# A fused vision-text block on eight cores: late projection stores moved into the attention block, weights turned by DMA, first head group split by two engines

## Chip, cores and metric

The kernel is one program on all 8 cores of one Trainium2 chip. The batch has 4 items; two cores share each item. The time is the device time in microseconds (us) of the slowest core, and smaller is better. The engines are called TensorE (PE, matmuls), VectorE (DVE), ScalarE (ACT), GpSimd (POOL) and SyncE (SP, which here only issues DMAs).

## What is computed

The reference embeds an image and a text and sends the 709 tokens of width 256 through two layers. Cut to what matters here:

```python
h = concat([tok_ref(x, ...), txt_ref(x_txt, ...)])          # 1 + 196 + 512 tokens
h = h + L0_attn(layernorm(h))        # 32 query heads of width 16, 8 key and value heads, causal
h = h + L0_ffn(layernorm(h))         # gate, up, down: ternary weights
h = h + L1_attn(layernorm(h))
h = h + L1_ffn(layernorm(h))         # w1, w2: ternary weights

# L0_attn
qkv = x @ Wqkv
q = qkv[..., :2 * Hx].reshape(Bx, 2 * NQ, Sx, HD)           # a reshape, not a transpose of heads
scores = einsum('bhqd,bhkd->bhqk', q, k) / sqrt(HD)
aw = softmax(where(causal, scores, -inf))

# the five feed-forward weights
scale = 1.0 / clip(mean(abs(w)), 1e-05)
wq = clip(round(w * scale), -1.0, 1.0) / scale
```

Because `q` is a reshape of the flat projection, a head group reads its rows from scratch in DRAM: every core stores its projections there and loads them back group by group.

## The kernel before

The program is a row of blocks. Each block gives every engine its own list of instructions, and all five engines meet at a barrier between two blocks. The order of the work is written out by hand; semaphores set who waits for whom.

**The embedding block** (`stage_embed`) builds the tokens `h`, loads the five feed-forward weights into `front.w` and takes the mean of their absolute values.

**The projection block** (`stage_qkv`) handles six token tiles of 128 tokens. For a tile, PE turns the normed tokens (`ps_x`), ACT copies them to `xT`, PE projects them to `ps_q` (512 columns) and `ps_kv` (256), ACT copies out the queries and DVE the keys and values into `o`. Between the tiles ACT rounds one weight (`round_up`), DVE clips it in two instructions (L825, L827) into the bf16 tile `tern`, PE turns it by 16 transposes into `ps_w` (`turn_weights`, L896), and ACT and DVE copy one half each into `gateT`, `upT`, `w1T`, `downT` or `w2T` (L849, L830). SP stores each tile with three DMAs (L791 to L793); after tiles 0 and 1 it waits until they have landed and loads head groups 0 and 1 (`load_group`, six DMAs). POOL waits for group 0 and cuts its queries and keys into three bf16 parts each (`split`, twelve instructions, L223 to L239), which stand side by side in `raw_stack`.

**The heads block** (`stage_heads`) does the first attention in 8 groups of 4 query heads and one key head. Every engine but PE begins by waiting until all stores have landed (`s_stored`). For group 0 PE turns the key and the four queries itself (`turn_k`, `turn_q`); DVE (`k_out`, L1142) and ACT (`q_out`, L1032) copy them out. For groups 1 to 7, SP turns the stack by six DMA transposes each (`turn_group`, L964), after POOL's split of the group and, from group 2 on, after PE's scores of group g-2 (`s_B`). PE computes scores twice: once for the row maxima (psA, read by DVE), once for the exponentials (psB, read by ACT). At the end of its list SP loads the second attention's weights (`load_attn1`) and waits for them.

## Time and profile before

| | |
|---|---|
| time, median of 3 runs | 492.93 us (492.76 to 519.74) |
| profiled execution, its time | 488.18 us |
| its span on the slowest core (core 1) | 486.3 us (the cores: 478.0 to 486.3) |
| busy PE / DVE / ACT / POOL | 387.1 / 341.0 / 288.1 / 182.0 us |
| instructions on that core | 8995 |

The span runs from the first to the last instruction of a core; what lies around it is the difference of 1.9 us to the time of the same execution. The busy shares are means over blocks with different limits, so a change in one block is read from the rows of that block. One of the three runs, at 519.74 us, lies far above the other two, which are 0.2 us apart.

### The profile page before, as it was taken

What the parts mean: (1) busy time and instruction counts of PE and PEld (TensorE: products, weight loads), DVE (VectorE), ACT (ScalarE), POOL (GpSimd) and SP (SyncE); (2) the same over time, 40 slices, a digit from 0 to 9 for tenths busy, and PEclk for the clock granted to TensorE, in tenths of its full rate; (3) what the DMA queues carried; (4) which work ended last, traced back from release to release, by engine and by line L of the source; (5) the groups of instructions that cost most, each with busy time, mean ns of one, the idle gap of its engine ahead of it and who ended that gap; (6) DMA issues with size and microseconds to landing.
All of it is one profiled execution on the core that took longest, in us unless ns stands there. A gap on an engine that the chain in (4) does not pass through costs nothing. (4 is left out here: it accounts for less than half of the span.)

```text
span 486.3 us, 8995 instructions; the slowest of 8 cores (478.0 to 486.3 us)
## 1 busy us (share of the span) xinstructions
PE 387.1 (80%) x3071; PEld 242.2 (50%) x3071; DVE 341.0 (70%) x1140; ACT 288.1 (59%) x573; POOL 182.0 (37%) x312
## 2 busy tenths in 40 slices
PE   0794695979898898998866757499999999996345
PEld 0483363534343444444444424387777777764114
DVE  3657595899887977977123798866666656664794
ACT  1356583587867867867621578436554665556384
POOL 7100238648548457403340144423333533321010
PEclk9965698599999999999977799799999999999655
DMA  8991046467655215279003210100000000000000
GB/s 180 267 263 13 9 89 160 68 78 108 91 39 82 51 35 82 41 154 193 3 1 121 75 56 1 54 1 1 1 2 1 2 1 1 1 1 1 1 1 32
DMA packets 94191, 28.70 MB, mean 59 GB/s; under 512 B 82163, under 2 KB 91786, under 8 KB 94146
## 3 DMA queue, kind: packets, MB, share of 16 engines
q1 hardware_dynamic: 92874, 26.65, 27.4%
q10 hardware_dynamic: 1272, 1.48, 1.4%
q8 instruction: 24, 0.39, 0.3%
q14 instruction: 21, 0.17, 0.1%
HBM read 17.76 MB, written 3.48 MB: 44 GB/s over the span
## 5 line engine op out<-in xcount | busy, mean ns | idle before, releaser
L1063 ACT ACTIVATE heads_e<-heads_psB 128x512 f32<-128x512 f32 (+3 forms) x160 | 86.1, 560 | 30.8 <-PE heads_psB L1244 29.3
L2149 ACT ACTIVATE attn_e<-attn_masked_scores,attn_negm 128x709 f32<-128x709 f32 (+5 forms) x96 | 58.5, 611 | 50.2 <-DVE attn_negm L2197 50.2
L2197 DVE CUSTOM_DVE_ANT_0 attn_masked_scores<-attn_psS,attn_mask 128x709 f32<-128x709 f32 (+5 forms) x96 | 49.3, 559 | 23.8 <-PE attn_psS L2293 13.9
L1244 PE MATMUL heads_psB<-heads_qkT 98*128 98x197 bf16 (+2 forms) x320 | 56.2, 266 | 11.7 <-ACT heads_e L1063 9.8
L1124 DVE CUSTOM_DVE_ANT_0 heads_masked<-heads_psA,raw_mask 128x454 bf16<-128x454 f32 (+3 forms) x128 | 50.3, 424 | 16.6 <-PE heads_psA L1233 16.4
L1233 PE MATMUL heads_psA<-heads_qkT 96*128 96x454 bf16 (+6 forms) x256 | 56.4, 304 | 3.1 <-DMA heads_qkT<-raw_stack 1.1
L1261 PE MATMUL heads_psO<-heads_e,heads_v 128*32 128x197 f32 (+5 forms) x640 | 50.1, 370 | 0.9 <-POOL heads_e L1009 0.9
L1119 DVE TENSOR_REDUCE heads_mpart<-heads_psA 128x1 f32<-128x512 f32 x64 | 41.5, 651 | 3.6 <-PE heads_psA L1233 3.3
L1244 PEld LDWEIGHTS heads_psB<-heads_qkT 98*128 98x128 bf16 x320 | 26.1, 98 | 34.2 <-ACT heads_qkT L1036 17.3
L1009 POOL TENSOR_SCALAR_AFFINE_SELECT heads_e<-heads_e 128x512 f32<-128x512 f32 (+1 forms) x48 | 27.3, 607 | 35.2 <-ACT heads_e L1063 35.2
L1233 PEld LDWEIGHTS heads_psA<-heads_qkT 96*128 96x128 bf16 (+1 forms) x256 | 19.9, 103 | 32.3 <-DVE heads_mpart L1119 13.1
L1942 POOL TENSOR_TENSOR attn_q_rest<-raw_raw,attn_q_upper 128x710 fp32r<-128x710 f32 x7 | 11.8, 1691 | 39.0 <-DVE attn_q_upper L1937 39.0
L1036 ACT ACTIVATE heads_qkT<-heads_psM 2x710 bf16<-2x710 bf16 x32 | 24.2, 755 | 2.8 <-PE heads_psM L1203 1.9
L1124 DVE CUSTOM_DVE_ANT_0 heads_masked<-heads_psA,raw_mask,heads_mpart 128x128 bf16<-128x128 f32 x64 | 24.4, 381 | 0.0
L1261 PEld LDWEIGHTS heads_psO<-heads_e,heads_v 128*32 128x32 f32 x640 | 16.9, 108 | 14.3 <-issue 11.1
L2329 PE MATMUL attn_psP<-all_wv,raw_raw 128*128 128x128 f32 x192 | 23.5, 279 | 0.0
L2329 PEld LDWEIGHTS attn_psP<-all_wv,raw_raw 128*128 128x128 f32 x192 | 22.1, 192 | 2.5 <-ACT raw_raw L2157 2.2
L2293 PE MATMUL attn_psS<-raw_raw 64*128 64x454 f32 (+3 forms) x128 | 20.3, 413 | 1.7 <-DVE attn_negm L2197 1.7
L995 POOL TENSOR_TENSOR all_att<-heads_w 128x128 f32<-128x128 f32 (+1 forms) x16 | 6.2, 388 | 38.6 <-DVE heads_w L1155 38.6
L2341 PE MATMUL attn_psO<-attn_e,attn_vp 128*64 128x355 f32 (+5 forms) x168 | 18.7, 342 | 0.0
L2149 ACT ACTIVATION_READ_ACCUMULATOR attn_e<-attn_masked_scores,attn_negm 128x1 f32 (+1 forms) x96 | 17.9, 187 | 0.0
L223 POOL TENSOR_TENSOR raw_stack<-raw_raw,raw_zero 128x480 bf16<-128x480 f32 x8 | 8.7, 1092 | 19.2 <-DMA raw_raw<-v_scratch 15.3
(414 smaller groups left out, 927.4 us busy)
## 6 DMA issues: line engine op xcount, KB each, us to landing
front_w<-in_L_ffn_w SPq DMA_DIRECT2D x2, 1024.0 KB, 15.7
q_scratch<-qkv_o SPq DMA_DIRECT2D x6, 256.0 KB, 2.1
raw_raw<-q_scratch SPq DMA_DIRECT2D x32, 48.0 KB, 2.7
front_w<-in_L_ffn_w_gate SPq DMA_DIRECT2D x1, 1024.0 KB, 15.0
front_w<-in_L_ffn_w_up SPq DMA_DIRECT2D x1, 1024.0 KB, 17.4
front_w<-in_L_ffn_w_down SPq DMA_DIRECT2D x1, 1024.0 KB, 16.5
all_wq<-in_L_attn_Wq SPq DMA_DIRECT2D x2, 512.0 KB, 8.4
all_wk<-in_L_attn_Wk SPq DMA_DIRECT2D x2, 512.0 KB, 7.5
```

What stands on the lines that cost most here:

```text
L1009: pool.affine_select(out=block, in_=block, compare_op=ALU.is_ge, fill=0.0, base=0, pattern=[[0, QH], [1, min(P, cols)]], channel_multiplie ...
L1036: act.activation(qT[96:98, n // QH % 2, n % QH, 0:T + 1], psMb[96:98, 0:T + 1], ACT.Copy).then_inc(s_mT, 1)
L1063: act.activation(e[:, s, r, B_AT[u]:B_AT[u] + B_COLS[u]], psB[:, (r + u) % 2, 0:B_COLS[u]], ACT.Exp, scale=HD ** -0.5).then_inc(s_exp, 1)
L1119: last = dve.tensor_reduce(far, scores, AX.X, ALU.max, negate=True)
L1124: last = dve.tensor_tensor_reduce(masked[0:rows, M_AT[i]:M_AT[i] + cols], scores, mask[0:rows, end - cols:end], -1.0, far if k0 else 3e38, ...
L1233: last = pe.matmul(psA[0:rows, bank, at:at + cols], qT[0:96, s, r, Q_AT[i]:Q_AT[i] + rows], kT[0:96, s, k0:k0 + cols], start=True, stop=True)
L1244: last = pe.matmul(psB[:, (r + u) % 2, at:at + cols], kT[0:ST, s, j * P:(j + 1) * P], qT[0:ST, s, r, q0:q0 + cols], start=True, stop=True)
L1261: last = pe.matmul(psO[32 * r:32 * r + 32, bank, c0:c0 + cols], v[:, s, j, :], e[:, s, r, at:at + cols], start=(j == 0), stop=final)
L2149: act.activation(e[0:rows, s, hh, E_AT[j]:E_AT[j] + w], masked[0:rows, u % 4, 0:w], ACT.Exp, bias=negm[0:rows, s, u:u + 1], scale=-1.0, ac ...
L2197: dve.tensor_tensor_reduce(masked[0:rows, u % 4, 0:w], psS[0:rows, b0:b0 + w], mask[0:rows, K_AT[j]:K_AT[j] + w], -1.0, 3e38, ALU.add, ALU ...
L2293: last = pe.matmul(psS[0:rows, at[hh]:at[hh] + 2 * Q_OWN[j]], kk[dims[hh], s, keys], q[dims[hh], s, :].rearrange("p (two n) -> p two n", t ...
L2329: last = pe.matmul(psP[:, t * P:(t + 1) * P], xT[:, c, t * P:(t + 1) * P], w_pair(wv, c, m), start=(c == 0), stop=(c == DC - 1))
```

## The change

1. The first three tiles' projections are stored in the projection block; the stores of tiles 3 to 5 are now the first DMAs of the heads block. POOL, ACT and DVE no longer begin that block with a wait for all stores; SP still does, before it loads group 2, and ACT does at group 1.
2. ACT runs one exponential on a dummy at the start of the heads block, which puts the load of the exponentials' table there.
3. PE no longer turns the feed-forward weights, and ACT and DVE no longer copy them out. DVE's last clip writes them in another order of 128-column pieces; five DMA transposes of 16 pieces each turn them, behind the transposes of groups 4 to 7 in SP's list. The clipped weights lie in the room of the second attention's weights, so `load_attn1` waits for the five transposes.
4. Group 0 is split by ACT (six activations) and POOL (six instructions) instead of POOL alone, and it begins when the queries and the key of the group are there; the values have a semaphore of their own.

```diff
@@ RawHeads: the split of group 0
+    def first_upper(self, act):
+        x, _, part, _, _, both = self.first_tiles()
+        act.wait_ge(self.s_raw[0], 80)
+        act.wait_ge(self.s_init, 3)
+        act.activation(part(both, 0), x, ACT.Copy).then_inc(self.s_first, 1)
+
+    def first_middle(self, act):
+        _, (t1, t2), part, q, kk, both = self.first_tiles()
+        act.wait_ge(self.s_step, 1)
+        act.activation(part(both, 3), t1, ACT.Copy).then_inc(self.s_first, 1)
+        act.wait_ge(self.s_first, 2)
+        act.activation(part(q, 2), part(q, 3), ACT.Copy).then_inc(self.s_first, 1)
+        act.activation(part(kk, 1), part(kk, 3), ACT.Copy).then_inc(self.s_first, 1)
+        act.wait_ge(self.s_step, 2)
+        act.activation(part(q, 5), t2[:, :, q, :], ACT.Copy).then_inc(self.s_first, 1)
+        act.activation(part(kk, 4), t2[:, :, kk, :], ACT.Copy).then_inc(self.s_first, 1)
+
+    def first_rests(self, pool):
+        x, (t1, t2), part, q, kk, both = self.first_tiles()
+        pool.wait_ge(self.s_raw[0], 80)
+        pool.wait_ge(self.s_first, 1)
+        pool.tensor_tensor(t1, x, part(both, 0), ALU.subtract).then_inc(self.s_step, 1)
+        pool.tensor_copy(part(q, 4), part(q, 0))
+        pool.wait_ge(self.s_step, 1)
+        pool.wait_ge(self.s_first, 2)
+        pool.tensor_tensor(t2, t1, part(both, 3), ALU.subtract).then_inc(self.s_step, 1)
+        pool.tensor_copy(part(q, 1), part(q, 0))
+        pool.tensor_copy(part(kk, 2), part(kk, 0)).then_inc(self.s_step, 2)
+        pool.wait_ge(self.s_first, 6)
+        pool.tensor_copy(part(kk, 5), part(kk, 0)).then_inc(self.s_split, 1)
...
@@ stage_qkv
-                for t in range(TILES):
+                for t in range(STORED_TILES):
...
-                heads.split(pool, 0, heads.s_step)
+                heads.first_rests(pool)
...
-                        dve.tensor_scalar(tern[order[t]][:, :, :], w[order[t]][:, :, :], -1.0, None, ALU.max).then_inc(s_tern, 1)
-                    for n in jobs_after(t)[1:2]:
-                        dve.wait_ge(s_wt, n + 1)
-                        dve.tensor_copy(jobs[n][2], ps_w[:, n % 2, :]).then_inc(s_wev[1], 1)
+                        dve.tensor_scalar(front.blocks[order[t]], w[order[t]][:, :, :].rearrange("p c (kc n) -> p c kc n", n=P), -1.0, None, ALU.max).then_inc(s_tern, 1)
...
-                    for n in jobs_after(t)[0:1]:
-                        weights_out(n)
+                    if t == 3:
+                        heads.first_upper(act)
+                    if t == 4:
+                        heads.first_middle(act)
...
-                    for n in jobs_after(t):
-                        turn_weights(n)
@@ stage_heads
+                def turn_weight(n):
+                    i = FFN_WEIGHTS[n]
+                    dst = (k.gateT, k.upT, k.downT, k.w1T, k.w2T)[n]
+                    size = FC * D // 2
+                    sp.dma_start_transpose(out=dst[:, :, :].rearrange("p a n -> p (a n)").rearrange("p (b n) -> p b n", n=P),
+                                           in_=k.room[:, (i - 1) * size:i * size].bitcast(BF16)).then_inc(k.s_wT, 16)
+
+                for t in range(STORED_TILES, TILES):
+                    front.store_tile(sp, t)
                 sp.wait_ge(front.s_stored, 48 * TILES)
...
                 for g in range(4, NG):
                     turn_group(g)
+                    turn_weight(g - 4)
+                turn_weight(4)
+                sp.wait_ge(k.s_wT, 16 * len(FFN_WEIGHTS))
                 k.load_attn1(sp)
...
-                act.wait_ge(front.s_stored, 48 * TILES)
+                act.activation(lt[:, 6:7], k.epsc[:, 0:1], ACT.Exp)
```

How the order of instructions changes is shown at three places. The first is SP's list around the end of the projection block, before: `qkv_o` holds the projections, `raw_raw` the loaded groups, and the branches are the blocks' ends.

```order
L793 DMA v_scratch<-qkv_o 128x128
L791 DMA q_scratch<-qkv_o 128x512 [waits qkv_kv_out,qkv_q_out]
L792 DMA k_scratch<-qkv_o 128x128
L793 DMA v_scratch<-qkv_o 128x128
L783 UNCONDITIONAL_BRANCH
L955 UNCONDITIONAL_BRANCH [waits barrier_Pool_Activation_PE_DVE_SP_release]
L200 DMA raw_raw<-q_scratch 128x6x16 [waits raw_projections_stored]
L200 DMA raw_raw<-q_scratch 128x6x16 x3
```

The same place now:

```order
L214 DMA v_scratch<-qkv_o 128x128
L829 UNCONDITIONAL_BRANCH
L982 UNCONDITIONAL_BRANCH [waits barrier_Pool_Activation_PE_DVE_SP_release]
L214 DMA q_scratch<-qkv_o 128x512
L214 DMA k_scratch<-qkv_o 128x128
L214 DMA v_scratch<-qkv_o 128x128
L214 DMA q_scratch<-qkv_o 128x512
L214 DMA k_scratch<-qkv_o 128x128
L214 DMA v_scratch<-qkv_o 128x128
L214 DMA q_scratch<-qkv_o 128x512
L214 DMA k_scratch<-qkv_o 128x128
L214 DMA v_scratch<-qkv_o 128x128
```

Nine stores moved from in front of the barrier to behind it; the load of group 2 still follows the last store.

The second place is ACT's list in the projection block from the fourth tile on, before:

```order
L858 ACTIVATE qkv_o<-qkv_ps_q 128x512 [waits qkv_projected]
L849 ACTIVATE all_w1T<-qkv_ps_w 128x1024 [waits qkv_weights_turned]
L840 ACTIVATE qkv_xT<-qkv_ps_x 128x256 [waits qkv_projected,qkv_turned]
L858 ACTIVATE qkv_o<-qkv_ps_q 128x512 [waits qkv_projected]
L849 ACTIVATE all_downT<-qkv_ps_w 128x1024 [waits qkv_weights_turned]
L858 ACTIVATE qkv_o<-qkv_ps_q 128x512 [waits qkv_projected]
L849 ACTIVATE all_w2T<-qkv_ps_w 128x1024 [waits qkv_weights_turned]
```

The same place now, with the waits for POOL's steps (`raw_split_step`):

```order
L894 ACTIVATE qkv_o<-qkv_ps_q 128x512 [waits qkv_projected]
L233 ACTIVATE raw_stack<-raw_raw 128x30x16 [waits raw_constants,raw_loaded0]
L880 ACTIVATE qkv_xT<-qkv_ps_x 128x256 [waits qkv_projected,qkv_turned]
L894 ACTIVATE qkv_o<-qkv_ps_q 128x512 [waits qkv_projected]
L239 ACTIVATE raw_stack<-raw_rest 128x30x16 [waits raw_split_step]
L241 ACTIVATE raw_stack<-raw_stack 128x6x4x16 [waits raw_first_parts]
L242 ACTIVATE raw_stack<-raw_stack 128x6x16
L244 ACTIVATE raw_stack<-raw_rest 128x6x4x16 [waits raw_split_step]
L245 ACTIVATE raw_stack<-raw_rest 128x6x16
L894 ACTIVATE qkv_o<-qkv_ps_q 128x512 [waits qkv_projected]
```

The copies of turned weights are gone, and the last tile's copy of the queries stands behind six pieces of the split.

The third place is the end of SP's list in the heads block. Before, the last group's transposes were followed at once by `DMA all_wp<-in_L_attn_Wproj`. Now:

```order
L991 DMA_TRANSPOSE heads_qkT<-raw_stack 128x5x128 [waits heads_scoresB,raw_split]
L991 DMA_TRANSPOSE heads_qkT<-raw_stack 128x5x128 x5
L999 DMA_TRANSPOSE all_w1T<-all_attention_weights 128x16x128
L999 DMA_TRANSPOSE all_w2T<-all_attention_weights 128x16x128
L134 DMA all_attention_weights<-in_L_attn_Wproj 128x2x256 [waits all_ffn_weights_turned]
```

Two transposes of weights and a wait for all five came in front of the loads.

## Rows read from the trace of the kernel before

**Rows 1.** Timeline of SP's queue, 76 to 99 us: start, duration, line, DMAs.

```profile
76.32 0.46 SPq L793 DMA_DIRECT2D v_scratch<-qkv_o  x1
...
80.69 0.44 SPq L793 DMA_DIRECT2D v_scratch<-qkv_o  x1
82.39 2.13 SPq L200 DMA_DIRECT2D raw_raw<-q_scratch  x4
...
90.85 7.75 SPq L964 DMA_TRANSPOSE heads_qkT<-raw_stack  x6
```

**Rows 2.** Timeline of PE; in brackets the idle time before and its releaser.

```profile
77.62 1.29 PE L896 MATMUL qkv_ps_w<-all_ident,front_tern 128*128 128x128 bf16 x16 [0.17 <-DVE front_tern L827]
81.54 0.51 PE L1191 MATMUL heads_psM<-all_ident,raw_stack 128*98 128x128 bf16 x6 [2.62 <-PEq L783]
...
100.92 0.58 PE L1233 MATMUL heads_psA<-heads_qkT 96*128 96x512 bf16 x2 [0.27 <-DMA heads_qkT<-raw_stack]
```

**Rows 3.** Timeline of DVE from the first tile to the heads block.

```profile
59.06 0.42 DVE L820 COPY qkv_o<-qkv_ps_kv 128x256 f32<-128x256 f32 x1 [5.46 <-PE qkv_ps_kv L887]
...
62.12 0.41 DVE L820 COPY qkv_o<-qkv_ps_kv 128x256 f32<-128x256 f32 x1
...
75.56 2.00 DVE L827 TENSOR_SCALAR front_tern<-front_w 128x2048 bf16<-128x2048 f32 x1
...
82.43 0.07 DVE L1085 MEMSET heads_negm<- 128x12 f32 x1 [2.78 <-DMA v_scratch<-qkv_o]
...
82.60 0.56 DVE L1142 COPY heads_qkT<-heads_psM 98x768 bf16<-98x768 bf16 x1
...
102.31 0.68 DVE L1119 TENSOR_REDUCE heads_mpart<-heads_psA 128x1 f32<-128x512 f32 x1
```

**Rows 4.** Timeline of POOL: the first and last piece of group 0's split, group 1's.

```profile
68.31 1.84 POOL L223 TENSOR_TENSOR raw_stack<-raw_raw,raw_zero 128x480 bf16<-128x480 f32 x1 [15.30 <-DMA raw_raw<-v_scratch]
70.23 2.15 POOL L225 TENSOR_TENSOR raw_rest<-raw_raw,raw_stack 128x480 f32<-128x480 f32 x1
...
80.18 0.26 POOL L239 CAST raw_stack<-raw_rest 128x96 bf16<-128x96 f32 x1
...
83.35 0.98 POOL L223 TENSOR_TENSOR raw_stack<-raw_raw,raw_zero 128x480 bf16<-128x480 f32 x1
```

**Rows 5.** Timeline of ACT: a query copy, a weight copy, the table load.

```profile
69.87 0.60 ACT L858 ACTIVATE qkv_o<-qkv_ps_q 128x512 f32<-128x512 f32 x1
70.45 1.03 ACT L849 ACTIVATE all_w1T<-qkv_ps_w 128x1024 bf16<-128x1024 bf16 x1
...
92.86 1.28 ACT L1063 ACT_TABLE_LOAD   x1
```

**Rows 6.** DVE forms by line: busy us, mean ns.

```profile
L827 DVE TENSOR_SCALAR front_tern<-front_w 128x2048 bf16<-128x2048 f32 x5 | 7.7, 1536 | 0.2
...
L498 DVE TENSOR_SCALAR front_tern<-front_w 128x768 bf16<-128x768 f32 x2 | 1.5, 808 | 0.0
```

**Rows 7.** Windows: us, busy PE, PEld, DVE, ACT, POOL, granted PE clock, DMA share, GB/s.

```profile
81.00:87.00 6.00, 3.25 (x22) 2.22 (x23) 1.61 (x5) 1.42 (x2) 4.35 (x7) 0.59 0.51 83
...
91.00:99.00 8.00, 7.26 (x48) 3.88 (x47) 6.99 (x32) 6.67 (x11) 3.87 (x5) 0.70 0.56 112
```

**Rows 8.** POOL's first diagonal cut of two consecutive groups: one period apart.

```profile
165.85 3.41 POOL L1009 TENSOR_SCALAR_AFFINE_SELECT heads_e<-heads_e 128x512 f32<-128x512 f32 x6 [3.82 <-ACT heads_e L1063]
...
184.59 3.41 POOL L1009 TENSOR_SCALAR_AFFINE_SELECT heads_e<-heads_e 128x512 f32<-128x512 f32 x6 [3.83 <-ACT heads_e L1063]
```

**Rows 9.** End of the heads block: SP's queue, then POOL's last instruction.

```profile
230.12 0.90 SPq L134 DMA_DIRECT2D all_bk<-in_L_attn_bk  x1
...
248.92 0.32 POOL L995 TENSOR_TENSOR all_att<-heads_w 128x64 f32<-128x64 f32 x1 [0.81 <-DVE heads_w L1155]
```

**Rows 10.** DMA issues: KB each, median us from issue to landing.

```profile
all_wq<-in_L_attn_Wq SPq DMA_DIRECT2D x2, 512.0 KB, 8.4
...
heads_qkT<-raw_stack SPq DMA_TRANSPOSE x42, 2.7
```

More of the change, by code:

```diff
@@ L211, in constants, with first_tiles @@
         pool.wait_ge(self.s_init, 3)
+    def first_tiles(self):
+        part = lambda rows, i: self.stack[:, 0, :, rows, i * HD:(i + 1) * HD]
+        return self.raw[:, 0, :, 0:5, :], [self.rest[:, i, :, :, :] for i in range(2)], part, slice(0, 4), slice(4, 5), slice(0, 5)
+    def first_upper(self, act):
[26 more added lines that the diff above has]
+        pool.tensor_copy(part(kk, 5), part(kk, 0)).then_inc(self.s_split, 1)
     def split(self, eng, g, step):
@@ L254, in __init__ @@
         self.rows, self.cols = rows, cols
-        self.x = k.sb(ctx, "x", [P, HALF * PATCH], F32)
+        n_x, n_t = HALF * PATCH, FC * D // 2
+        self.x = k.room[:, 5 * n_t:5 * n_t + n_x]
         self.w = [k.sb(ctx, f"w{i}", [P, rows[i], cols[i]], F32) for i in range(6)]
-        self.tern = [k.sb(ctx, f"tern{i}", [P, rows[i], cols[i] + (P // 2 - PX_BLOCK if i == TOK else 0)], BF16) for i in range(6)]
+        self.tern = [k.sb(ctx, "tern0", [P, rows[TOK], cols[TOK] + P // 2 - PX_BLOCK], BF16)]
+        for i in FFN_WEIGHTS:
+            self.tern.append(k.room[:, (i - 1) * n_t:i * n_t].bitcast(BF16).rearrange("p (c n) -> p c n", c=rows[i]))
+        self.blocks = {i: k.room[:, (i - 1) * n_t:i * n_t].bitcast(BF16).rearrange("p (kc c n) -> p c kc n", c=rows[i], n=P) for i in FFN_WEIGHTS}
         self.asum = k.sb(ctx, "asum", [P, 6], F32)
@@ L767, in stage_qkv @@
         s_stored = heads.s_stored
+        heads.projections = o
         s_tot, s_unit, s_mag, s_min, s_tern = sem("totals_ready"), sem("unit_step"), sem("rounded"), sem("clipped_above"), sem("tern_ready")
-        s_wt, s_wev = sem("weights_turned"), [sem(f"weights_out{i}") for i in range(2)]
         order = [GATE, UP, W1, DOWN, W2]
-        jobs = []
-        for i, dst in ((GATE, k.gateT), (UP, k.upT), (W1, k.w1T)):
-            for kc in range(DC):
-                jobs.append((i, [(c, kc, c * P) for c in range(FC)], dst[:, kc, :]))
-        for i, dst in ((DOWN, k.downT), (W2, k.w2T)):
-            for half in range(2):
-                jobs.append((i, [(c, 4 * half + kc, kc * D + c * P) for kc in range(4) for c in range(DC)],
-                             dst[:, 4 * half:4 * half + 4, :].rearrange("p a c -> p (a c)")))
-        jobs_after = lambda t: range(2 * (t - 1), 2 * t) if t else range(0)
         with nc.Block() as block:
@@ L888, in project @@
                     last.then_inc(s_mm, 1)
-                def turn_weights(n):
-                    i, blocks, _ = jobs[n]
-                    pe.wait_ge(s_tern, order.index(i) + 1)
-                    if n >= 2:
-                        pe.wait_ge(s_wev[n % 2], n // 2)
-                    for row, col, at in blocks:
-                        last = pe.transpose(ps_w[:, n % 2, at:at + P], tern[i][:, row, col * P:(col + 1) * P], k.ident[:, :])
-                    last.then_inc(s_wt, 1)
                 turn(0)
@@ L1011, in period @@
                     if g < NG:
-                        pool.wait_ge(front.s_raw[g], 96)
+                        if g:
+                            pool.wait_ge(front.s_raw[g], 96)
+                        else:
+                            pool.wait_ge(front.s_v, 16)
                         if g >= 2:
@@ L1052, in period @@
                     s = g % 2
+                    if g == 1:
+                        act.wait_ge(front.s_stored, 48 * TILES)
                     if g >= 2:
```

38 lines of the change are left out of this document (20 added, 18 removed).

## The prediction

> **What bounds the kernel now.** I read the timelines of the five engines between 58 and 108 us side by side, since every part of the change acts there or behind it, and then SP's queue up to the end of the heads block. No engine is busy all the time there; what matters is who is last at the barrier between the projection block and the heads block, and what PE and DVE wait for behind it. That is SP. Its last store is issued at 80.69 and takes 0.44, so it ends at 81.13 [rows 1]. PE, idle for 2.62 us, begins the new block at 81.54, 0.41 later [rows 2]. DVE waits 2.78 us until that store has landed and starts `k_out` only at 82.60 [rows 3], and the four query turns of PE, DVE's maxima and the exponentials hang on `k_out`. POOL is the second latest: its split of group 0 starts at 68.31 and ends at 80.44 [rows 4]. PE's last weight turn ends at 78.91 [rows 2]. So stores, split and weight turns must all move if the barrier is to move, and the change touches all three.
>
> **Part 1, the stores.** SP's last instruction in front of the barrier is now tile 2's last store, which before ended at 76.32 + 0.46 = 76.78 [rows 1]. Nothing ahead of it is changed: tile 1's landing and group 1's loads precede it, and tile 2 was projected long before. SP reaches the barrier 81.13 - 76.78 = 4.35 us earlier. DVE's wait for the landing goes too: after the barrier PE turns the key from 76.78 + 0.41 = 77.19, takes 0.51, and DVE's copy can start at 77.75 instead of 82.60. That is **4.85 us**. The nine stores are issued behind the barrier: the three of a tile take 80.69 + 0.44 - 76.78 = 4.35 for nine, so they end near 81.5, land 1.7 later (80.69 to 82.39 before), and group 2's load starts near 82.7, 0.3 later than before [rows 1]. Its six DMAs stand in front of group 1's transposes, which could start at 82.7 + 4.3 = 87.0 instead of 90.85. POOL's split of group 1, 7.5 us long, starts near 78.3 instead of 83.35 [rows 4] and ends near 85.8, so SP's own queue is what is late next: 3.85 us ahead of before, not 4.85. PE waits for these transposes at 100.92, by 0.27 us [rows 2]. It will wait 1.3 us instead, but DVE took its next group of maxima only at 102.31 [rows 3], 1.4 us behind that wait's end, so the loss to the block is between 0 and 1.0 us; I take 0.1. The next transposes wait for PE's scores and follow the shift.
>
> **Part 2, the table.** The load takes 1.28 us just before the first exponential [rows 5]. Now it lies between the barrier and the first `q_out`, where ACT has nothing to do. On the path it was worth little: PE runs there at 0.59 and 0.70 of its clock and is busy 7.26 of 8 us [rows 7], and ACT's `q_out` between the exponentials waits for PE's turn, not for the table. I take 0.1, with 0 and 1.0 as ends (DVE idles 1.0 us in that window: 8.00 - 6.99).
>
> **Part 3, the weights.** Gone are 80 transposes on PE, five copies of 1.03 on ACT [rows 5] and five shorter ones on DVE. This earns nothing itself; it decides whether the others reach the barrier before SP. PE has no more than the projections and ends near 74. DVE's first tile round lasts from 59.06 to 62.12 [rows 3], 3.06 us without a weight copy in it: three such rounds end at 68.2. The five clips into bf16 took 7.7 us together, the last two 2.00 each [rows 3, 6], so the others (7.7 - 4.0) / 3 = 1.23; the last two rounds are 0.77 longer for it and lack 0.3 of norming: 3.6 each, to 75.4, and a copy to 75.8. That is 1.0 us ahead of SP.
> The clip now writes pieces of 128 columns in another order. The bounds for one are 1.23 (nothing changes) and the rate of the clip with scattered elements, 808 ns for 768 [rows 6], 2.15 us for 2048. I take the old durations, as the pieces are still contiguous runs. At 2.15 for all five the first three rounds take 0.92 more and the last two 0.15 more each: DVE would reach the barrier at 75.8 + 2.8 + 0.3 = 78.9, and 78.9 - 76.8 = 2.1 of the 4.85 us would be gone.
> What the trace shows for the five clips is 1.23 three times and 2.00 twice, all five with even outer sizes. The Trainium skill (VectorE: DVE Perf Modes, What auto-detection actually checks) says that a one-source operation in SBUF gets two results a cycle when the outermost non-unit sizes of source and destination are both even or equal; the new pieces keep that (8 or 2), so by this rule all five would take 1.23, DVE would end near 74.3, and the sum would be the same 4.85, with more room. The two rows of 2.00 do not agree with it, and the measured rows are what I use.
>
> The five DMA transposes come on SP. Six transposes of 5 pieces take 7.75 us [rows 1], 0.26 a piece, so 16 pieces take 4.2 us; the lower bound is one such DMA, 1.3 us, and the upper one the 8.4 us to landing of a plain DMA of the same 512 KB [rows 10]. I take 4.2, the same kind of work. A period of the heads block is 184.59 - 165.85 = 18.74 us [rows 8]; group transposes use 7.9 of it, 10.8 are free, so four hide. The last two and the wait for landing stand in front of `load_attn1`: it starts 2 x 4.2 + 2.7 = 11.1 us later [rows 10]. Its last DMA, issued at 230.12, landed near 232.8 before if it took the 2.7 of the transposes, and the block ended at 249.24 [rows 9, 10]: 16.4 us are free. Both ends move with the shift, so 5.3 remain and the price is nothing. It stays nothing until one transpose takes (16.4 - 2.7) / 2 = 6.9 us.
> For 512 KB this row-based price is 125 GB/s. The Trainium skill (Advanced Engine Details and Errata, X-Bar Transpose (TRN2)) expects 350 to 400 GB/s; by it, as an estimate, one weight would take 1.4 us, and the price is nothing either.
>
> **Part 4, the split of group 0.** Its key landed some 0.7 us before its values, near 67.6. ACT is free after tile 3's query copy, two weight copies earlier than 69.87 [rows 5], near 68. Then: upper part 0.6, POOL's rest 2.15 (its row under DVE's load, [rows 4]) to 70.8; ACT first needs tile 4's projection, so middle part from 71.7 to 72.3; POOL's second rest 2.1 to 74.4; ACT's last two copies 0.8 to 75.2; its copy of tile 5's queries 0.6 to 75.8, beside POOL's last 0.26. Before, POOL needed until 80.44. Behind ACT's waits are queued only its own pieces and tile 5's query copy, whose store is now behind the barrier. All this hides under SP's 76.78 by 1.0 us; with POOL's extra copy of 0.5 in the way, by 0.5.
>
> **Sum.** 4.85 (stores, with landing) + 0.1 (table) - 0.1 (group 1's transposes) = 4.85; PE will have idled some 3 us more before the key's turn and may find its clock already at the lower level (half, as the 0.59 that follows shows [rows 7]), where the 0.51 of the key's turn [rows 2] can at most double: -0.5 at worst, and I take -0.15. I take **4.7 us**. The profiled execution goes from 488.18 (span 486.3 and 1.9 around it) to 483.5. The timed median lies 4.75 above the profiled time; the shift is the same for it: 492.93 - 4.7 = **488.2 us**. Nothing behind the heads block is changed.
>
> **Rivals.**
> *A. Another engine is last at the barrier.* The rearranged clips at 2.15, or ACT and POOL taking turns more slowly than their rows, bring the barrier to 78.9: the gain is 4.7 - 2.1 = 2.6, the time 490.3 us. For it: only 1.0 us of room, and the two clips at 2.00. Against: the piece runs stay contiguous.
> *B. PE's clock does not shift with the work.* It was 0.59 from 81 to 87 and 0.70 from 91 to 99 us [rows 7], so the rise to the full clock lies in the second of these windows. If it comes when it came before and not 4.7 us earlier, DVE waits for PE some 4.7 us longer as it did there, for 1.0 of 8 us up to twice that share: 0.6 to 1.2, and as much again for ACT's part at worst, some 1.5 in all: 489.7.
> *C. The weight transposes come to bound the block's end.* This ends slower. One mechanism: a transpose of 16 pieces in one DMA takes far more than 16/5 of the five-piece one. It costs from 6.9 us each and eats the whole gain from (16.4 + 4.7 - 2.7) / 2 = 9.2. At 12 each the loads would end 2 x 12 + 2.7 - 16.4 = 10.3 after the heads' own end: +5.6, 498.5. Beyond 10.8 the group transposes would be late too. Against it: the upper bound of 8.4 would cost 3.1 and leave 1.6 of gain.
> *D. The heads block starts 5 us earlier and steadies faster,* the table and DVE's idle time paying in full: 5.8, 487.1.
>
> **Chances.** Forecast with D 0.70 (486.5 to 489.3), A 0.14, B 0.09, C 0.07. The range for 8 in 10 takes A and B in and leaves C: 485.5 to 491.8, with 1 us of spread of the medians at each end. What a measurement of this kernel can tell from no change is about 2%, 9.9 us: faster than 483.1 needs twice what any part holds, 0.03; slower than 502.8 needs C at 14 us a transpose ((16.4 + 4.7 + 9.9 - 2.7) / 2), with the group transposes late, 0.05; within, 0.92.
>
> **What would show it.** Right: SP's last store in front of the barrier near 76.8 and PE's first turn 0.4 behind, `k_out` near 77.8; ACT's and DVE's last instruction of the block by 76; the table load before 79; PE waiting near 1 us for group 1's transposes; the load of `all_wp` behind two weight transposes of some 4 us each and a landing; the heads block ending 4.7 us earlier and still by POOL. Wrong: clips over 2 us in the first three rounds, a weight transpose over 7 us, or a gap of all engines in front of the second attention's first block.

## The result, and the profile after

| | before | after |
|---|---|---|
| median of 20 runs each, on one chip | 492.85 us (487.85 to 523.58) | 488.26 us (484.37 to 493.02) |
| ratio after / before | | 0.9916, 95% interval 0.9895 to 0.9938 |
| profiled execution, its span | 488.18, 486.3 us (core 1) | 489.75, 488.0 us (core 4) |
| PE / DVE / ACT / POOL busy | 387.1 / 341.0 / 288.1 / 182.0 us | 384.7 / 337.7 / 285.9 / 177.6 us |

The change makes the kernel 4.1 us faster by the ratio (3.1 to 5.2); the prediction was 4.7 us and 488.2. In some executions, of whatever kernel, the cores of one die ran at a lower clock throughout (20.6 us a period in place of 18.74); the ratios leave such executions out, and the figures from traces leave out such cores. The two profiled executions differ the other way, so spans say nothing here: the cores begin this stretch at different times (53 to 61 us), because of the embedding block that the change doesn't touch, and core 4, the slowest after, begins last, at 60.74, and is one of the cores that wait below. All comparisons below are therefore made inside a trace, from DVE's copy of the first tile (59.06 in [rows 3], 60.74 below) to `k_out`, and to PE's first matmul of the block behind the heads. For 8 cores each, the means are:

| first tile copy to ... | before | after |
|---|---|---|
| `k_out` | 22.70 (22.35 to 23.54) | 18.62 (18.40 to 18.69) |
| PE's first instruction behind the heads block | 190.65 (190.0 to 191.5) | 188.60 (185.4 to 191.7) |

At `k_out` 4.1 us are there on average, 3.7 to 4.9 from the shortest such stretch before to the longest. Behind the heads block 2.05 are left on average, between a full 5.2 and less than nothing. Where the other half goes is the second question of this study.

**The barrier before, on the other cores.** [Rows 1] to [rows 5] and the prediction are read from core 1. There SP is last, 22.07 us behind the first tile's copy, and POOL has ended at 21.38. On the seven other cores it is the other way round: POOL ends its split 21.37 to 21.82 behind the copy and SP its last store 20.79 to 21.45. Core 6, whose first copy stands at 54.66, before:

```profile
75.02 0.44 SPq L793 DMA_DIRECT2D v_scratch<-qkv_o  x1
```

```profile
75.79 0.26 POOL L239 CAST raw_stack<-raw_rest 128x96 bf16<-128x96 f32 x1
76.39 0.51 PE L1191 MATMUL heads_psM<-all_ident,raw_stack 128*98 128x128 bf16 x6 [1.87 <-PEq L783]
77.01 0.56 DVE L1142 COPY heads_qkT<-heads_psM 98x768 bf16<-98x768 bf16 x1
```

POOL ends at 76.05, 0.59 behind SP, and PE's turn follows 0.34 later. So on most cores the split was the last piece in front of the barrier, and the stores the next.

**The barrier after.** DVE's timeline, core 4 (answers to [rows 3]):

```profile
60.74 0.42 DVE L863 COPY qkv_o<-qkv_ps_kv 128x256 f32<-128x256 f32 x1 [5.54 <-PE qkv_ps_kv L925]
...
62.66 1.23 DVE L870 TENSOR_SCALAR all_attention_weights<-front_w 128x2048 bf16<-128x2048 f32 x1
...
74.99 2.00 DVE L870 TENSOR_SCALAR all_attention_weights<-front_w 128x2048 bf16<-128x2048 f32 x1
76.91 0.41 DVE L863 COPY qkv_o<-qkv_ps_kv 128x256 f32<-128x256 f32 x1
...
79.43 0.56 DVE L1186 COPY heads_qkT<-heads_psM 98x768 bf16<-98x768 bf16 x1 [0.78 <-PE heads_psM L1235]
```

PE's, ACT's and POOL's around the barrier (answer to [rows 2, 5] and [rows 4]):

```profile
73.84 1.03 PE L925 MATMUL qkv_ps_kv<-front_wqkv,qkv_xT 128*128 128x256 f32 x4
78.47 0.85 PE L1235 MATMUL heads_psM<-all_ident,raw_stack 128*98 128x128 bf16 x6 [3.61 <-PEq L829]
```

```profile
76.54 0.58 ACT L894 ACTIVATE qkv_o<-qkv_ps_q 128x512 f32<-128x512 f32 x1
78.44 1.28 ACT L1088 ACT_TABLE_LOAD   x1 [1.32 <-PEq L829]
```

```profile
72.36 1.50 POOL L253 COPY raw_stack<-raw_stack 128x384 bf16<-128x384 bf16 x1
73.82 2.09 POOL L256 TENSOR_TENSOR raw_rest<-raw_rest,raw_stack 128x480 f32<-128x480 f32 x1
75.85 1.50 POOL L257 COPY raw_stack<-raw_stack 128x384 bf16<-128x384 bf16 x1
...
77.50 0.26 POOL L260 COPY raw_stack<-raw_stack 128x96 bf16<-128x96 bf16 x1
```

And SP's queue (answers to [rows 1]):

```profile
77.00 0.45 SPq L214 DMA_DIRECT2D v_scratch<-qkv_o  x1
78.43 0.32 SPq L214 DMA_DIRECT2D q_scratch<-qkv_o  x1
...
83.96 2.13 SPq L205 DMA_DIRECT2D raw_raw<-q_scratch  x4
...
88.19 7.92 SPq L991 DMA_TRANSPOSE heads_qkT<-raw_stack  x6
...
105.75 8.13 SPq L991 DMA_TRANSPOSE heads_qkT<-raw_stack  x6
```

The list ends at 77.12 for ACT, 77.32 for DVE, 77.45 for SP and 77.76 for POOL: four engines within 0.64 us. POOL is last by 0.31, since its two copies of 384 elements took 1.50 each beside DVE's clips, and not the 0.5 that was assumed for one. The clips take what they took in their old order: 1.23 three times, 2.00 twice. PE's first turn takes 0.85 in place of 0.51: the granted clock had fallen to half 2.4 us ahead of `k_out`.

**The heads block.** POOL's first cuts of two consecutive groups after, core 4, 21.90 us apart where a core without a wait has 17.8:

```profile
106.98 3.40 POOL L1048 TENSOR_SCALAR_AFFINE_SELECT heads_e<-heads_e 128x512 f32<-128x512 f32 x6 [7.50 <-ACT heads_e L1108]
128.88 3.41 POOL L1048 TENSOR_SCALAR_AFFINE_SELECT heads_e<-heads_e 128x512 f32<-128x512 f32 x6 [10.74 <-ACT heads_e L1108]
```

Between them PE waits for group 2's transposes:

```profile
115.06 0.34 PE L1288 MATMUL heads_psB<-heads_qkT 98*128 98x197 bf16 x2
117.77 0.84 PE L1277 MATMUL heads_psA<-heads_qkT 96*128 96x512 bf16 x2 [2.37 <-DMA heads_qkT<-raw_stack]
```

Windows of the same place (columns as in [rows 7]); the third figure from the right is the granted clock:

```profile
114.00:116.00 2.00, 1.40 (x21) 0.68 (x16) 0.93 (x8) 1.81 (x4) 1.92 (x3) 1.00 0.56 95
116.00:118.00 2.00, 0.23 (x1) 0.11 (x2) 0.00 (x0) 0.00 (x0) 2.00 (x7) 0.99 0.38 38
118.00:120.00 2.00, 2.00 (x12) 0.49 (x11) 1.38 (x4) 0.60 (x1) 0.14 (x1) 0.50 0.74 72
120.00:122.00 2.00, 2.00 (x16) 0.65 (x15) 0.75 (x3) 0.60 (x1) 0.00 (x0) 0.66 0.86 82
122.00:124.00 2.00, 1.88 (x25) 1.09 (x24) 1.53 (x11) 1.87 (x4) 0.00 (x0) 1.00 0.57 54
```

PE idles 2.4 us and then works for some 3 us at the lower of its two levels (1.2 of 2.4 GHz). A wait of 2.4 us costs 21.90 - 17.8 = 4.1 us here; the 1.7 beyond the wait itself is what some 3 us at half the clock lose. Core 0 pays the same (wait 2.55, period 22.01), and core 2 waits 2.68 for group 1's transposes, one stretch earlier (29.57 from `k_out` to the first cut, where others have 26.7 to 27.6).

Over the eight cores the loss behind `k_out` splits so. The first stretch, from `k_out` to POOL's first cut, takes 27.60 on average in place of 27.02 (0.6 lost). Period 1, from there to the first cut of the next group, takes 18.99 in place of 17.78 (1.2 lost). Period 2 takes the same as before, and all that follows 0.3 more.

**The weights.** SP's queue after, core 4: three of the five transposes, and the load that answers to [rows 9]; then POOL's last instruction and PE's next:

```profile
155.13 1.82 SPq L999 DMA_TRANSPOSE all_gateT<-all_attention_weights  x1
...
212.83 2.11 SPq L999 DMA_TRANSPOSE all_w1T<-all_attention_weights  x1
214.98 2.55 SPq L999 DMA_TRANSPOSE all_w2T<-all_attention_weights  x1
219.72 0.38 SPq L134 DMA_DIRECT2D all_attention_weights<-in_L_attn_Wproj  x1
...
238.91 0.95 SPq L136 DMA_DIRECT2D all_bk<-in_L_attn_bk  x1
```

```profile
250.76 0.32 POOL L1034 TENSOR_TENSOR all_att<-heads_w 128x64 f32<-128x64 f32 x1 [0.81 <-DVE heads_w L1199]
```

```profile
252.44 1.51 PE L1515 MATMUL proj_psT<-all_identf,all_att 128*128 128x128 f32 x6 [2.53 <-PEq L160]
```

On this core a weight takes 1.82 to 2.55 us to issue and 4.3 to 4.7 to land, not 4.2 to issue. The loads are issued 10.9 us before the block's last instruction, so the weights cost nothing on the path.

### The profile page after: what moved, and what is told of

The parts are those of the page before. It is cut to its first block and busy times, and to the rows that moved or that the text cites. A ratio compares the mean times of both kernels' runs of the same rounds, so it can differ in the third digit from the quotient of the medians.

```text
span 488.0 us, 8819 instructions; the slowest of 8 cores (478.6 to 488.0 us)
## 1 busy us (share of the span) xinstructions
PE 384.7 (79%) x2988; PEld 239.3 (49%) x2991; DVE 337.7 (69%) x1135; ACT 285.9 (59%) x575; POOL 177.6 (36%) x306
## 5 line engine op out<-in xcount | busy, mean ns | idle before, releaser
L1108 ACT ACTIVATE heads_e<-heads_psB 128x512 f32<-128x512 f32 (+3 forms) x160 | 86.1, 560 | 36.2 <-PE heads_psB L1288 34.7
L1277 PEld LDWEIGHTS heads_psA<-heads_qkT 96*128 96x128 bf16 (+1 forms) x256 | 20.0, 103 | 35.4 <-DVE heads_mpart L1163 12.8
L2373 PE MATMUL attn_psP<-all_attention_weights,raw_raw 128*128 128x128 f32 x192 | 23.5, 279 | 0.0
L2373 PEld LDWEIGHTS attn_psP<-all_attention_weights,raw_raw 128*128 128x128 f32 x192 | 22.1, 192 | 2.5 <-ACT raw_raw L2201 2.2
L2385 PE MATMUL attn_psO<-attn_e,attn_vp 128*64 128x355 f32 (+5 forms) x168 | 18.7, 342 | 0.0
L1247 PE MATMUL heads_psM<-all_ident,heads_mS 128*2 128x128 bf16 (+1 forms) x192 | 15.7, 219 | 1.1 <-DVE heads_mS L1182 1.0
```

Of the source, the lines that this page charges most:

```text
L1108: act.activation(e[:, s, r, B_AT[u]:B_AT[u] + B_COLS[u]], psB[:, (r + u) % 2, 0:B_COLS[u]], ACT.Exp, scale=HD ** -0.5).then_inc(s_exp, 1)
L1277: last = pe.matmul(psA[0:rows, bank, at:at + cols], qT[0:96, s, r, Q_AT[i]:Q_AT[i] + rows], kT[0:96, s, k0:k0 + cols], start=True, stop=True)
L2373: last = pe.matmul(psP[:, t * P:(t + 1) * P], xT[:, c, t * P:(t + 1) * P], w_pair(wv, c, m), start=(c == 0), stop=(c == DC - 1))
```

## The experiments

*k* is the stretch from the first tile's copy to `k_out`; *n* is the one to PE's first instruction behind the heads block. First stretch and periods are those of the section above. Of these runs only e6, e7 and e8 gave a ratio; the ratios expected of the others stay untested, and those runs are judged by their traces alone.

**What made the barrier earlier.** Each of the first three runs undoes one part of the change.

e1_stores_front, all stores in the projection block again:

```diff
-STORED_TILES = 3
+STORED_TILES = 6
```

> The changed kernel with all six tiles stored in the projection block again; the other three parts stay. Theory 1 (the gain is the earlier barrier, 4.35 us of SP's issue time, and every engine must get there): SP is again last at the barrier, some 22.1 us after DVE's first tile copy, and DVE copies the key some 22.9 us after that copy instead of 18.6; nearly the whole gain goes, ratio to before 0.999 (0.997 to 1.001). Theory 2 (the gain comes from less work on PE, ACT and DVE, or from DMA turning the weights): about 0.992, as with the whole change.

Its barrier, core 0: SP's last store and PE's first turn.

```profile
75.12 0.45 SPq L214 DMA_DIRECT2D v_scratch<-qkv_o  x1
```

```profile
76.37 0.85 PE L1235 MATMUL heads_psM<-all_ident,raw_stack 128*98 128x128 bf16 x6 [8.18 <-PEq L829]
```

Measured: k 22.14 to 23.69 on six cores, mean 23.0, so all of the 4.1 us are back. PE's last work had ended 8.18 us before. On these cores SP ended 20.4 to 21.9 us behind the first copy, and every other engine by 17.6. n is 191.2 on average.

e2_pe_turns, PE turns the weights again and ACT and DVE copy them out:

```diff
+                    for n in jobs_after(t):
+                        turn_weights(n)
...
-                    turn_weight(g - 4)
-                turn_weight(4)
-                sp.wait_ge(k.s_wT, 16 * len(FFN_WEIGHTS))
```

> The changed kernel with PE turning the feed-forward weights in the projection block and ACT and DVE copying them out, as before; no DMA transposes of weights. Theory 1: PE's last turn and ACT's and DVE's last copies come 20.6 us or more after DVE's first tile copy, against 17.0 for the last engine of the changed kernel, so 3.6 us of the gain go: ratio 0.999 (0.997 to 1.000). Theory 2 (the stores alone make the gain): 0.992.

ACT's end at the barrier, core 2:

```profile
74.12 1.01 ACT L903 ACTIVATE all_w2T<-qkv_ps_w 128x1024 bf16<-128x1024 bf16 x1
75.76 1.28 ACT L1116 ACT_TABLE_LOAD   x1 [0.63 <-PEq L840]
```

Measured: k 21.83 or 21.84 on all eight cores: 3.2 us back, now with ACT last, by a copy of a turned weight. n is 192.6, 1.9 later than before, with waits of 1.0 to 2.4 us for group 1's transposes on seven cores.

e3_pool_split, POOL alone splits group 0:

```diff
-                heads.first_rests(pool)
+                heads.split(pool, 0, heads.s_step)
...
-                    if t == 3:
-                        heads.first_upper(act)
-                    if t == 4:
-                        heads.first_middle(act)
```

> The changed kernel with group 0 split by POOL alone, in twelve instructions (it still does not wait for the values). Theory 1: POOL ends 20.7 us after DVE's first tile copy (21.4 before, less 0.7 for the values), 3.7 us later than the last engine of the changed kernel: ratio 0.999 (0.998 to 1.000). Theory 2 (the stores alone make the gain): 0.992.

POOL's end at the barrier, core 5, which DVE reached at 73.50:

```profile
75.78 0.26 POOL L288 CAST raw_stack<-raw_rest 128x96 bf16<-128x96 f32 x1
76.35 0.12 POOL L1021 MEMSET heads_v<- 128x12 f32 x1 [0.31 <-POOLq L829]
```

Measured: k 21.34 to 22.04 on eight cores, mean 21.55: 2.9 us back, with POOL last. n is 190.4 on average.

e5_stores_alone is the change with only its first part: the edits of e2 and e3 and no exponential ahead.

```diff
-                heads.first_rests(pool)
+                heads.split(pool, 0, heads.s_step)
...
+                        turn_weights(n)
...
-                act.activation(lt[:, 6:7], k.epsc[:, 0:1], ACT.Exp)
```

> Of the four parts only the moved stores (and the dropped waits for their landing) stay: PE turns the weights, POOL splits group 0 alone, no dummy exponential. Theory 1 (all engines must reach the barrier): POOL, 20.7 us after DVE's first tile copy, or PE's weight turns at 20.6 are last instead of SP at 22.1, so the barrier comes about 1.3 us earlier and 0.5 us of landing wait goes: gain 1.0 to 1.9 us, ratio 0.997 (0.996 to 0.998). Theory 2 (stores alone make the gain): 0.992.

Measured: k 21.82 to 22.35, mean 22.1: the stores alone gain 0.6 us at the barrier, below the 1.0 to 1.9 expected. POOL is last on all eight cores, 20.84 to 21.38 us behind the first copy, as it was before on seven: there was little for the stores alone to gain. n is 192.3 on average, 1.7 **later** than before, since six of eight cores had waits of 0.9 to 2.6 us for group 1's transposes, which SP reached late behind nine stores and a load. The three parts don't add; they are one step that needs all three.

e4_no_table, without the exponential on the dummy:

```diff
-                act.activation(lt[:, 6:7], k.epsc[:, 0:1], ACT.Exp)
```

> The changed kernel without the dummy exponential, so the table is loaded in front of the first real one. My sum gives this part 0.1 us (0 to 1.0): ratio 0.992, not told apart from the whole change; the trace should show the 1.28 us load between ACT's first copy of maxima and its first exponential, with PE hardly waiting. If the table carries the part of the gain that I gave it at most, 1.0 us: 0.994.

ACT's timeline, core 0: the table load is back in front of the first exponential.

```profile
83.40 1.28 ACT L1107 ACT_TABLE_LOAD   x1
84.69 1.09 ACT L1107 ACTIVATE heads_e<-heads_psB 128x512 f32<-128x512 f32 x2
```

Measured: `k_out` to the first cut 27.26 to 27.55 on four cores, against 26.7 to 27.57 of the changed kernel's cores without a wait. The table is worth 0 within 0.3 us. n is 185.75 to 187.14 on these four: without a wait for the transposes of groups 1 and 2, the whole gain of 4.1 us arrives (190.65 - 186.5).

**Where the gain is given back.** My first theory was SP's list: in the changed kernel SP issues nine stores and two loads per period between transposes, and reaches group 2's late. e6_queue moves the loads:

```diff
+                sp.wait_ge(front.s_stored, 48 * STORED_TILES)
+                front.load_group(sp, 2)
                 for t in range(STORED_TILES, TILES):
...
                 front.load_group(sp, 3)
+                turn_group(2)
+                sp.wait_ge(front.s_stored, 48 * TILES)
                 front.load_group(sp, 4)
-                turn_group(2)
                 front.load_group(sp, 5)
                 front.load_group(sp, 6)
```

> The changed kernel with another order in SP's list of the heads block: group 2's load (it needs tiles 0 to 2 alone) in front of the nine stores, group 3's between the transposes of groups 1 and 2, group 4's behind those of group 2. Theory 3 (SP's list is now as late as PE's scores when group 2 is to be turned; on cores 0, 4 and 7 of the changed kernel's trace PE waits 0.6 to 2.6 us for these transposes, its clock falls, and period 1 lasts up to 22.0 us instead of 17.8): the transposes of group 2 start when PE's scores allow it, no period 1 over 18.6 us, and on the slowest core 0.5 to 3 us are gained: ratio 0.989 (0.986 to 0.991). If those waits are the DMA engines' own pace and not the list: 0.992.

PE's wait in the next period, core 0:

```profile
133.60 0.58 PE L1278 MATMUL heads_psA<-heads_qkT 96*128 96x512 bf16 x2 [2.71 <-DMA heads_qkT<-raw_stack]
```

Measured: period 1 is 17.83 or 17.84 on every core, so with the loads moved no core waits for group 2. Period 2 is 21.5 to 26.1, as three loads now stand in front of group 3's transposes, and n is 190.7, what it was before the change. Ratio to before 0.9937 (0.9887 to 0.9987).

e7_warm tries to keep PE's clock up instead, by three extra matmuls in front of the barrier and three behind each of two early steps of the heads block; nothing uses their results. e8_both is e6 and e7.

```diff
+                for _ in range(3):
+                    pe.matmul(ps_x[:, 0, :], xT[:, 0, 0:P], wqkv[:, 0, 0:512], start=True, stop=True)
...
+                def keep_busy(n):
+                    for _ in range(n):
+                        pe.matmul(psB[:, 0, :], k.ident[:, :], mask[:, :], start=True, stop=True)
+
                 turn_k()
+                keep_busy(3)
...
                 turn_q(0)
+                keep_busy(3)
```

> The changed kernel with PE kept busy where it idled around the barrier: three fp32 matmuls of 512 columns behind the last projection, three bf16 ones behind the key's turn and three behind the first query's; their results are overwritten. Theory 4 (the heads block begins at the lower clock because PE idles 3.6 us in front of it, and that costs time although DVE is the busier engine there): the granted clock stays at 1.00 for some part of the first 15 us and the distance from DVE's key copy to POOL's first diagonal cut shrinks from 27.5 us by 1 to 2: ratio 0.989. If DVE bounds that stretch: 0.992, and the distance stays 27 or more.

> The changed kernel with the other order of SP's list and with PE kept busy around the barrier, both at once. If both theories hold, the gains add: ratio 0.986 (0.983 to 0.990); if only one holds, 0.989; if neither, 0.992. With an earlier end of group 0's scores SP's list is needed even earlier, so the sum may be somewhat less than both.

Measured for e7: the first stretch is 26.55 to 26.66 on three cores (1 us shorter than the 27.55 of the changed kernel) and 29.5 to 30 on the rest, where PE waited 2.5 to 3.6 us for group 1's transposes. n is 189.3, ratio 0.9943 (0.9914 to 0.9972). For e8: n 189.5 on six cores, ratio 1.0028 (0.9970 to 1.0087); these cores wait 1.0 to 1.6 us for group 2 or more than that for group 3. Neither reached the ratio that its theory gave (0.989 and 0.986). A PE that starts faster meets the transposes sooner. Nor is the low clock gone: on core 1 of e7 it is 1.00 from 76 to 90 us and then 0.50 in this window (columns as in [rows 7]):

```profile
94.00:112.00 18.00, 15.75 (x79) 8.56 (x83) 12.37 (x55) 10.77 (x21) 7.46 (x16) 0.50 0.59 82
```

e9_one_load gives each period one load, and has group 2's in front of the stores as e6 has; e10_one_load_warm is e9 with e7's matmuls.

```diff
                 front.load_group(sp, 3)
+                turn_group(2)
+                sp.wait_ge(front.s_stored, 48 * TILES)
                 front.load_group(sp, 4)
-                turn_group(2)
+                turn_group(3)
                 front.load_group(sp, 5)
-                front.load_group(sp, 6)
-                turn_group(3)
-                front.load_group(sp, 7)
                 for g in range(4, NG):
                     turn_group(g)
+                    if g + 2 < NG:
+                        front.load_group(sp, g + 2)
```

> The changed kernel with SP's list paced by one group load a period: group 2's load in front of the nine stores, then the transposes of group 1, load 3, transposes 2, load 4, transposes 3, load 5, and so on. Theory 3 (what is lost behind the barrier is SP's list, which has two loads between two groups' transposes in periods 0 and 1, and three in the order tried before it): no period 1 above 18.0 us and no period 2 above 19.0 us on any undisturbed core, and 185 to 186.5 us from DVE's first tile copy to PE's first instruction of the next block, against 185.4 to 191.7 in the changed kernel's trace (mean 188.6). Time: ratio to before 0.985 to 0.990. If the waits come from the DMA engines' own pace, some cores still show periods above 20 us and the mean stays near 188.

> The same with PE kept busy around the barrier by nine matmuls whose results are overwritten. With PE kept busy alone, the first stretch was 26.6 us on the cores where group 1's transposes came in time (27.5 without it) and 29.5 to 30 where PE waited up to 3.6 us for them. If the earlier start of group 1's transposes cures that wait: first stretch 25.7 to 26.7 us on all undisturbed cores, 1 us less than the other kernel of this call, ratio 0.983 to 0.988. If POOL's split of group 1 is the limit there, PE waits 1 to 2 us for the transposes on most cores and the two kernels are alike.

Measured for e9: period 1 is 17.83 or 17.84 on seven of eight cores, period 2 is 18.73 to 18.95 (after: 18.73 to 20.37), n is 186.3 on average. For e10: n 188.2, with first stretches of 28.4 to 29.6 on four cores that waited 1.4 to 2.6 us for group 1, where 26.7 at most was expected of all. e11_again is the changed kernel, unaltered, beside them:

> The changed kernel once more, unaltered, beside the two others on the same chip. It gives a second trace of eight cores: theory 3 expects one to four of its undisturbed cores with a period 1 or 2 above 20 us and PE's wait for transposes in front of it, as on cores 0 and 4 before; if that was a single trace's accident, all periods 1 lie below 18.1. Ratio to before 0.992.

Measured: n 187.8 on six cores; two of them had waits for group 2 of 1.6 us and periods of 20.93 and 21.05. The last run repeats e9:

> The same program as e9_one_load: the change with one group's load a period instead of two in a row. It is run again for a time of its own against the kernel before. If the late transposes of groups 2 and 3 were what the change lost, periods 1 and 2 of the heads block are 17.8 and 18.7 to 19.0 us on at least 7 of 8 cores, the next block begins 186.0 to 186.6 us behind the first tile's copy (mean of the cores), and the ratio to the kernel before is 0.985 to 0.989. If e9's gain was chance, it is that of the changed kernel, 0.9895 to 0.9938.

Measured on six cores: period 1 is 17.83, 17.84, 18.70, 19.61, 20.79 and 17.84, so the expectation of seven in eight fell; period 2 is 18.73 to 19.34; n is 188.5 on average (185.8 to 192.7). Over both executions e9's program has n = 187.2 (14 cores), the changed kernel 188.2 (14 cores). One us in favour of one load a period is not shown.

**What the last run turned up.** In e12 SP was idle for 7.18 us before group 2's transposes on core 6, and PE still waited for them. So the list was not late there; the landing was. Group 2's six transposes after, core 4 and, as the second fence, core 6, which had no wait:

```profile
L991 SPq DMA_TRANSPOSE heads_qkT<-raw_stack x6: 1272/1279/1530, 105.7 to 112.6; - x6
...
DMA to landing us min/median/max: 2.7/2.7/5.1
```

```profile
L991 SPq DMA_TRANSPOSE heads_qkT<-raw_stack x6: 1239/1280/1287, 101.6 to 108.2; - x6
...
DMA to landing us min/median/max: 2.7/2.7/2.8
```

One of core 4's six landed 5.1 us behind its issue. The DMA view of core 4 from 114.8 to 114.9, that is 2.2 us behind the last issue, has this row (packets, MB, share of 16 engines' time in the window):

```profile
q8 instruction: 1, 0.02, 112.4%
```

By the queue's kind it is a fetch of program code, one packet of 16 KB, whose time is 1.124 x 0.1 x 16 = 1.8 us of one DMA engine. The same two rows for e12, core 6, and for e9, core 2, the one core of e9 that waited:

```profile
DMA to landing us min/median/max: 2.6/2.7/4.4
...
q8 instruction: 1, 0.02, 82.8%
```

```profile
DMA to landing us min/median/max: 2.6/2.7/4.3
...
q8 instruction: 1, 0.02, 81.7%
```

I then took the fetch's time and the landing of the last transpose of group 2 from all 14 traces, 112 cores. Where a fetch falls 1.1 to 2.6 us behind the last issue (37 cores), 23 landed in 4.2 to 5.2 us and 14 in 2.7 or 2.8. Where it falls later or not near it (75 cores), 74 landed in 2.7 or 2.8 and one in 4.0; that one had its fetch 0.4 us ahead of the last issue. The 14 have something in common: all their fetches fall 2.18 us or more behind the last issue, near the time at which the transpose lands anyway, and the 15 cores with a fetch at 1.1 to 2.15 were all late. In the kernel before, no core had one at group 2; it lay 6.2 to 7.5 us behind the last issue there, and lies 1.1 to 4.8 behind it after.

At group 3 the kernel before had one on every core, 1.0 to 1.9 us behind the last issue, and all eight landings took 3.9 to 4.7. Core 1, before, and the fetch 1.7 us behind:

```profile
DMA to landing us min/median/max: 2.6/2.8/4.6
...
q8 instruction: 1, 0.02, 57.0%
```

PE waited 0.55 to 0.92 us for them on five of the eight, and period 2 of the kernel before is 19.3 to 19.8 where later ones are 18.74. So the change did not bring this delay: the kernel before had it too, one group later. Over groups 2 and 3 of all traces there are 224 such landings: with no fetch from 1.2 us ahead of the last issue to 2.65 behind it, all 122 took 2.8 at most, and with one there 88 of 102 took 3.3 to 5.2. Group 1 agrees: after, core 2 (fetch 2.1 us behind the last issue, landing 4.3, wait 2.68), and e12, core 5 (1.2, 4.7, wait 3.74, where the transposes also started late). That the fetch delays the transpose is what these counts say; no run moved a fetch on purpose, so it isn't shown by intervention. The Trainium skill (DMA: Bandwidth & Descriptors, Issuing engines are not separate DMA queues) says that DMAs started by the scalar, sync or gpsimd engine end up on the same 16 DMA engines and interleave; the counts fit that, with code as the second stream.

## Why the prediction came out as it did

The time was right, and so was the step it rests on: the barrier comes earlier once stores, turns and split have all moved. Not every term was, and that 488.2 and 488.26 agree so closely is luck, as the gain was 4.1 and not 4.7 and terms below err both ways.

- **The barrier, 4.85 us.** Right for the core it was read from: core 4 after against core 1 before [rows 3] is 23.54 - 18.69 = 4.85. Over eight cores it is 4.1, and "that is SP" holds on core 1 alone. On the seven others POOL's split was last, 21.4 to 21.8 us behind the first copy, and the gain there is part 4's: on core 6 POOL comes at 17.02 in place of 21.38, which is 4.36, less 0.4 for a slower release and 0.3 for the slower turn; measured, 22.35 - 18.69 = 3.66. e1, e2 and e3 show that all of stores, turns and split must move, as the first part said. That core 4's 18.69 is what the prediction gives (77.75 - 59.06) to the last digit is luck: the last engine was there 17.02 behind the first tile's copy and not 17.72 (76.78 - 59.06), the release took 0.71 and not 0.41, and the turn with its hand-over 0.96 and not 0.56.
- **Room of 1.0 us (part 4, rival A).** DVE came 16.58 behind the first copy (16.74 predicted) and ACT 16.38 (16.74). POOL's term is mis-sized: one extra copy was allowed for, at 0.5, and there were two of 1.50, so POOL came at 17.02, behind SP's 16.71. Rival A, another engine last, held in its mechanism, and cost nothing, since SP was itself 1.0 us earlier than worked out.
- **The clips.** Right: 1.23 and 2.00 as before, whatever the order of the pieces. The Trainium skill (VectorE: DVE Perf Modes, What auto-detection actually checks) would have had 1.23 five times; the two rows of 2.00 do not agree with it, after as before.
- **The table, 0.1.** Right: 0 (e4).
- **Clock, -0.15, and rival B.** Mis-sized. The first turn lost 0.34, and the rise of the clock did not follow the work wholly: the first stretch is 27.44 to 27.57 on five of eight cores after and 26.9 to 27.0 on seven of eight before, 0.5 us. By the clock records it follows the time of the rise to 1.00: 13.0 to 14.1 us behind `k_out` on those seven and 14.5 to 15.2 on four of the five (on the fifth, core 3, it fell a second time at 18.7); core 6 before, with its rise at 15.0, has 27.52. Rival B held in part.
- **Group 1's transposes, -0.1.** Right on most cores. SP's own queue was late next, as said: on core 4 they start 8.76 us behind `k_out` in place of 8.25 [rows 1, 3], at once behind the load, and seven cores had no wait above 0.5 us, in place of the 1.3 expected. The eighth waited 2.68.
- **"The next transposes wait for PE's scores and follow the shift."** This step failed. Group 2's do start 25.5 to 26.3 us behind `k_out` on five cores, as before (25.7 to 26.3). On cores 0 and 7 SP's list held them up by 1.1 us. And a landing delayed beside a code fetch came on top on core 0 and alone on core 4. On core 4 PE asks for them 117.77 - 2.37 - 79.43 = 35.97 us behind `k_out`, and the undelayed ones land at 34.7 to 35.4, so the room is 0.6 to 1.3 us. Behind the waits of 2.4 and 2.55 us PE's clock fell too, and each cost about 4.1. Of the 2.05 us given back on average this took 1.2; the first stretch (core 2's wait, and the later rise of the clock) took 0.6. The timed runs kept more (4.1 by the ratio), so the mean execution had fewer such waits than the profiled one, or the slowest core gained more than the mean. The second trace, e11, has 187.8 on six cores, and the two together 188.2, which does not say which.
- **The weights, 0.** Right in the sum, wrong in the price: 1.8 to 2.6 us and not 4.2, as the cost does not go by the piece (5 pieces take 1.28 us to issue, 16 take 2.0 at the median). The last two and their landing take 219.72 - 212.83 = 6.9 us and not 11.1. Counted by the issue, 512 KB in 1.82 to 2.55 us is 288 to 206 GB/s; counted to the landing, 4.3 to 4.7 us, it is 122 to 112. The Trainium skill (DMA: Bandwidth & Descriptors, Latency and other measured facts) has 261 for a transpose with a non-contiguous middle dimension; the five rows lie around it by the issue and below it by the landing.

## What to carry to other kernels

List every engine's arrival at a barrier before pricing an edit, and on every core: before the change SP was last on the one core that was read and POOL on the seven others. Here four engines lay within 0.64 us after the change, each of three edits undone cost 2.9 to 4.4 us, and the first one alone was worth 0.6 in front of the barrier and a loss behind it. A step that "follows the shift" has to be followed to its landing: note how much room PE has in front of each DMA, since PE, after waiting 2.4 us, paid again in its clock. And look for the program's own code fetches in the DMA view when one core of eight waits and the others don't: relative to group 2's transposes they lay 6.2 to 7.5 us behind in one kernel and 1.1 to 4.8 in the other.

## What the runs showed of the hardware

- A 16 KB code fetch took 0.9 to 2.8 us of one DMA engine (1.8 after on core 4, 0.9 before on core 1). With one 1.0 to 2.15 us behind the last transpose of group 2 or 3, all 34 landed in 3.9 to 5.2 us in place of 2.7; with none from 1.2 ahead to 2.65 behind, none of 122 did.
- POOL's bf16 copy of 128 x 384 takes 0.50 us with no clip of DVE beside it (before, core 1, at 78.64) and 1.50 beside DVE's fp32 clips (72.36 and 75.85 above), its subtraction 1.09 (before, at 84.41) and 2.09.
- After 2.4 us without work PE's granted clock was 0.50 for some 3 us (windows above). In e6 waits of 2.60 and 2.68 us on cores 3 and 5 left it at 1.00, with periods of 21.50 and 21.59; waits of 2.36 to 2.78 on four others were followed by 0.50, with 22.77 to 23.17.
- After 3.61 us without work PE's next instruction took 0.85 in place of 0.51 on core 4; after 3.54 us on cores 2 and 5 of the same execution it still took 0.51, and the clock fell 0.3 to 0.4 us behind `k_out`.
